# Cross-attention over sixteen batches: the loop over the middle batches is written out, and every wait compares with a constant

## What was changed

The loop becomes a loop of the program that writes the kernel: all turns are written out in each engine's program, and `n` is always a plain number. `wait_alone`, which put an increment of an otherwise unused semaphore behind each wait on a register's value, is gone; a plain wait on a constant stands in its place. The order of the work and the buffers stay as they were.

```diff
-        waits_passed = sem("waits_passed")
...
         def batches(eng, body):
             body(None, None, 0, False)
             body(None, 0, 1, True)
-            with eng.Fori(1, B - 1) as b:
+            for b in range(1, B - 1):
                 body(b - 1, b, b + 1, False)
             body(B - 2, B - 1, None, False)
             body(B - 1, None, None, False)
-
-        def wait_alone(eng, semaphore, value):
-            eng.wait_ge(semaphore, value)
-            if not isinstance(value, int):
-                eng.sem_inc(waits_passed, 1)
...
-                    wait_alone(dve, s_ready, tile_no(n, p, i))
+                    dve.wait_ge(s_ready, tile_no(n, p, i))
```

More of the change, by code:

```diff
@@ L240, in load_input @@
                     if i == 0 and not is_first(n):
-                        wait_alone(sp, xc_split[t], n * DT)
+                        sp.wait_ge(xc_split[t], n * DT)
                     sp.dma_start(raw_input(t, i), (xt if t == "x" else ct)[n, i * P:(i + 1) * P, :]).then_inc(
@@ L256, in load_mask @@
                     if not is_first(n):
-                        wait_alone(sp, masked, tile_no(n - 1, PAIRS - 1, 2 * q + 1))
+                        sp.wait_ge(masked, tile_no(n - 1, PAIRS - 1, 2 * q + 1))
                     sp.dma_start(mask_sb[:, q, :], mask[n, 0, q * P:(q + 1) * P, :]).then_inc(mask_in[q], DMA)
@@ L262, in load_acc @@
                     if not is_first(n):
-                        wait_alone(sp, stored[q], n * DMA)
+                        sp.wait_ge(stored[q], n * DMA)
                     sp.dma_start(acc[:, q, :], x[n, q * P:(q + 1) * P, :]).then_inc(acc_in[q], DMA)
@@ L267, in store @@
                 for q in tiles:
-                    wait_alone(sp, normed, out_no(n, q))
+                    sp.wait_ge(normed, out_no(n, q))
                     sp.dma_start(out[n, q * P:(q + 1) * P, :], acc[:, q, :]).then_inc(stored[q], DMA)
@@ L274, in transpose_probs @@
                     if q == 0 and not (is_first(n) and p < 2):
-                        wait_alone(sp, pv_ready, n * PAIRS + p - 1)
+                        sp.wait_ge(pv_ready, n * PAIRS + p - 1)
                     if q == 0 and is_first(n) and p == 1:
@@ L278, in transpose_probs @@
                     if 2 * q + 1 in POOL_TILES:
-                        wait_alone(sp, *split_done(n, p, 2 * q))
-                    wait_alone(sp, *split_done(n, p, 2 * q + 1))
+                        sp.wait_ge(*split_done(n, p, 2 * q))
+                    sp.wait_ge(*split_done(n, p, 2 * q + 1))
                     sp.dma_start_transpose(
@@ L863, in input_maximum @@
                     if i == 0 and not is_first(n):
-                        wait_alone(dve, bound_multiplied, 3 * n)
-                    wait_alone(dve, xc_in[DT * c + i], (n + 1) * DMA)
+                        dve.wait_ge(bound_multiplied, 3 * n)
+                    dve.wait_ge(xc_in[DT * c + i], (n + 1) * DMA)
                     nc.vector.tensor_reduce(xc_max[t][:, i:i + 1], raw_input(t, i), AXIS.X, ALU.max,
@@ L872, in bound_products @@
                 for t in "xc":
-                    wait_alone(dve, xc_max_taken[t], (n + 1) * DT)
-                wait_alone(dve, bound_summed, bound_no(n - 1))
+                    dve.wait_ge(xc_max_taken[t], (n + 1) * DT)
+                dve.wait_ge(bound_summed, bound_no(n - 1))
                 for c in range(3):
@@ L918, in mask_and_max @@
                     if p == 0 and i == 0:
-                        wait_alone(dve, score_scale_ready, n + 1)
+                        dve.wait_ge(score_scale_ready, n + 1)
                     if p == 0 and i % 2 == 0:
                         dve.wait_ge(mask_in[q], (n + 1) * DMA)
-                    wait_alone(dve, s_ready, tile_no(n, p, i))
+                    dve.wait_ge(s_ready, tile_no(n, p, i))
                     nc.vector.tensor_tensor_reduce(
@@ L975, in take_moments @@
                 for q in range(QT):
-                    wait_alone(dve, stats_done, out_no(n, q))
+                    dve.wait_ge(stats_done, out_no(n, q))
                     nc.vector.bn_aggr(moments[:, q, :], stats[:, q, :]).then_inc(moments_done, 1)
@@ L1196, in scale_input @@
                 for i in tiles:
-                    wait_alone(pool, xc_rounded[t], n * DT + i + 1)
-                    wait_alone(pool, xc_max_taken[t], n * DT + i + 1)
+                    pool.wait_ge(xc_rounded[t], n * DT + i + 1)
+                    pool.wait_ge(xc_max_taken[t], n * DT + i + 1)
                     nc.gpsimd.tensor_scalar(raw_input(t, i), raw_input(t, i), scale[:, c:c + 1], 1.0, ALU.mult,
@@ L1203, in split_input @@
                 for i in tiles:
-                    wait_alone(pool, xc_scaled[t], n * DT + i + 1)
+                    pool.wait_ge(xc_scaled[t], n * DT + i + 1)
                     nc.gpsimd.tensor_tensor(xc16[t][:, i, 1, :], raw_input(t, i), xc16[t][:, i, 0, :],
@@ L1212, in scale_biases @@
                     else:
-                        wait_alone(pool, scale_ready, bound_no(n))
-                        wait_alone(pool, qk_split[w.upper()], n * PAIRS)
+                        pool.wait_ge(scale_ready, bound_no(n))
+                        pool.wait_ge(qk_split[w.upper()], n * PAIRS)
                     nc.gpsimd.tensor_scalar(bias_sb[w][:, :], bias_col[w][:, :], scale[:, c:c + 1], w_scale[w], ALU.mult,
@@ L1219, in negate_max @@
                 for q in queries:
-                    wait_alone(pool, masked, tile_no(n, p, 2 * q + 1))
+                    pool.wait_ge(masked, tile_no(n, p, 2 * q + 1))
                     cut = slice(2 * q, 2 * q + 2)
@@ L1225, in scale_sums @@
             def scale_sums(n, p, j):
-                wait_alone(pool, exp_done, tile_no(n, p, 4 * j + 3))
+                pool.wait_ge(exp_done, tile_no(n, p, 4 * j + 3))
                 cut = slice(4 * j, 4 * j + 4)
@@ L1232, in normalize_probs @@
                 for i in tiles:
-                    wait_alone(pool, p_rounded, tile_no(n, p, i))
+                    pool.wait_ge(p_rounded, tile_no(n, p, i))
                     nc.gpsimd.tensor_scalar(probs[:, i % E_TILES, :], probs[:, i % E_TILES, :],
@@ L1241, in split_probs @@
                     sem_done, count = split_done(n, p, i)
-                    wait_alone(pool, p_normalized, count)
+                    pool.wait_ge(p_normalized, count)
                     nc.gpsimd.tensor_tensor(p16[:, q, a, 1, :], probs[:, i % E_TILES, :], p16[:, q, a, 0, :],
@@ L1249, in add_bo @@
                         pool.wait_ge(bo_ready, 1)
-                    wait_alone(pool, acc_in[q], (n + 1) * DMA)
+                    pool.wait_ge(acc_in[q], (n + 1) * DMA)
                     nc.gpsimd.tensor_tensor(acc[:, q, :], acc[:, q, :], bo_b[:, :], ALU.add).then_inc(bo_added, 1)
```

## The program it belongs to

```python
# q = x: 16 x 512 x 512; k = v = ctx: 16 x 512 x 512; mask: 16 x 1 x 512 x 512, all float32; H, DH = 16, 64
Q = (q @ Wq + bq).reshape(b, s, H, DH).transpose(0, 2, 1, 3)
K = (k @ Wk + bk).reshape(b, s, H, DH).transpose(0, 2, 1, 3)
V = (v @ Wv + bv).reshape(b, s, H, DH).transpose(0, 2, 1, 3)
scores = jnp.einsum('bhqd,bhkd->bhqk', Q, K) / jnp.sqrt(jnp.float32(DH))
scores = scores * mask
attn = jax.nn.softmax(scores, axis=-1)
ctx = jnp.einsum('bhqk,bhkd->bhqd', attn, V)
out = ctx.transpose(0, 2, 1, 3).reshape(b, s, H * DH) @ Wo + bo
x = q + out
return (x - mean(x)) * rsqrt(var(x) + 1e-5) * gamma + beta
```

## Where the time went without the edit

| | |
|---|---|
| time, median of 3 runs | 2252.9 us (2248.44 to 2253.84) |
| the profiled execution's own time | 2253.91 us |
| its span in the profile | 2252.1 us |
| granted clock of PE, mean | 0.979 |
| busy: PE, DVE, ACT, POOL | 94%, 86%, 79%, 46% |
| matmuls, weight loads | 12348, 12348 |
| DMA engines: mean traffic | 161 GB/s |
| instructions in the profile | 46384 |

### One profiled run, no edit

The page is one execution under the profiler, slowest core; times in us unless marked ns, Lnnn a source line. Parts: engine busy times, 40 slices in busy tenths (PEclk is TensorE's granted clock), DMA queues, the critical chain, the costliest instruction groups (busy, mean ns, idle before and its releaser), DMA issues.

```text
span 2252.1 us, 46384 instructions
## 1 busy us (share of the span) xinstructions
PE 2119.7 (94%) x12348; PEld 886.9 (39%) x12348; DVE 1933.0 (86%) x4283; ACT 1782.9 (79%) x3809; POOL 1038.0 (46%) x1576
## 2 busy tenths in 40 slices
PE   2699999999999999999999999999999999999985
PEld 1234444444444344444444444443444434444432
DVE  6779988898988898888989888898988888988882
ACT  3579798887969879697887969788796978879781
POOL 2116263463726436273543726355372634537234
PEclk8799999999999999999999999999999999999997
DMA  6359789697887969789697868969697896968783
GB/s 219 70 118 177 161 155 206 129 191 142 174 182 145 197 131 187 152 168 195 130 196 141 184 145 171 194 133 194 142 183 157 159 203 129 192 140 176 143 157 87
DMA packets 1117594, 363.28 MB, mean 161 GB/s; under 512 B 1073504, under 2 KB 1073504, under 8 KB 1117408
## 3 DMA queue, kind: packets, MB, share of 16 engines
q1 hardware_dynamic: 1114288, 361.58, 78.2%
q10 hardware_dynamic: 3120, 0.01, 0.1%
HBM read 76.30 MB, written 16.78 MB: 41 GB/s over the span
## 4 chain that ended last, share of the span: by engine, by line
PE 75%; issue 8%; POOL 7%; DVE 6%; ACT 2%; DMA 1%; POOLq 0%; DVEq 0%; ACTq 0%; SPq 0%
PE fill_ps L396 17%; PE fill_ps L397 16%; PE fill_ps L398 16%; PE score_ps L449 13%; PE ctx_ps L470 11%; POOL raw L1199 3%; DVE score_ps L923 2%; ACT probs L621 1%; DVE p L937 1%; POOL bk_scaled L1215 1%; DVE small L805 1%; POOL neg_max L1222 1%; DVE k L952 1%; ACT p L635 1%; POOL cT L1205 1%
## 5 line engine op out<-in xcount | busy, mean ns | idle before, releaser
L621 ACT ACTIVATE probs<-score_ps,neg_max 128x512 f32<-128x512 f32 x1024 | 695.8, 693 | 187.3 <-POOL neg_max L1222 181.7
L923 DVE CUSTOM_DVE_ANT_0 score_ps<-score_ps,mask_sb,small 128x512 f32<-128x512 f32 x1024 | 723.6, 753 | 93.6 <-PE score_ps L449 89.6
L635 ACT ACTIVATE p<-probs,inv_sum 128x512 f16<-128x512 f32 x1024 | 675.0, 724 | 132.9 <-DVE inv_sum L931 92.2
L937 DVE SCALAR_TENSOR_TENSOR p<-probs,inv_sum,p 128x512 f16<-128x512 f32 x896 | 677.6, 792 | 47.9 <-issue 38.1
L1222 POOL TENSOR_SCALAR neg_max<-row_max 128x2 f32<-128x2 f32 x512 | 142.4, 278 | 681.1 <-DVE row_max L923 664.7
L449 PE MATMUL score_ps<-k,q 64*128 64x512 f16 x3072 | 397.8, 380 | 15.3 <-ACT probs L621 8.9
L470 PE MATMUL ctx_ps<-pT,v 128*64 128x512 f16 x3072 | 359.8, 384 | 18.6 <-DMA pT<-p 15.6
L1228 POOL TENSOR_SCALAR down_sum<-row_sum 128x4 f32<-128x4 f32 x256 | 67.9, 265 | 393.9 <-ACT probs L621 385.5
L470 PEld LDWEIGHTS ctx_ps<-pT,v 128*64 128x64 f16 x3072 | 165.7, 110 | 205.4 <-issue 72.5
L449 PEld LDWEIGHTS score_ps<-k,q 64*128 64x128 f16 x3072 | 129.9, 94 | 263.8 <-ACT probs L621 80.9
L396 PE MATMUL fill_ps<-wv,cT 128*128 128x512 f16 x512 | 197.4, 385 | 31.6 <-DVE k L952 25.8
(11 more groups left out here) (91 smaller groups left out, 2992.0 us busy)
## 6 DMA issues: line engine op xcount, KB each, us to landing
raw<-in_xt SPq DMA_DIRECT2D x64, 256.0 KB, 3.2
raw<-in_ct SPq DMA_DIRECT2D x64, 256.0 KB, 3.2
mask_sb<-in_mask_Bx1xSxS_fk SPq DMA_DIRECT2D x64, 256.0 KB, 3.2
acc<-in_x SPq DMA_DIRECT2D x64, 256.0 KB, 3.0
out<-acc SPq DMA_DIRECT2D x64, 256.0 KB, 2.4
pT<-p SPq DMA_TRANSPOSE x512, 4.5
wq_staged<-in_L_xattn_Wq SPq DMA_DIRECT2D x4, 512.0 KB, 7.1
wk_staged<-in_L_xattn_Wk SPq DMA_DIRECT2D x4, 512.0 KB, 10.7
```

The source lines that it names most:

```text
L621: nc.scalar.activation(probs[:, i % E_TILES, :], score_ps[:, i % 4, :], ACT.Exp, bias=neg_max[:, p % 2, i:i + 1], accum_out=row_sum[:, p % ...
L635: nc.scalar.activation(p16[:, q, a, 0, :], probs[:, i % E_TILES, :], ACT.Copy, scale=inv_sum[:, p % 2, i:i + 1]).then_inc(p_rounded, 1)
L923: nc.vector.tensor_tensor_reduce(out=score_ps[:, i % 4, :], in0=score_ps[:, i % 4, :], in1=mask_sb[:, q, :], scale=score_scale, scalar=-3. ...
L937: nc.vector.scalar_tensor_tensor(out=p16[:, q, a, 1, :], in0=probs[:, i % E_TILES, :], scalar=inv_sum[:, p % 2, i:i + 1], in1=p16[:, q, a, ...
```

## A guess before measuring

The prediction took TensorE, busy 94% of the span, to set the pace in the middle of the kernel; removing 13 branches at 2.05 us each gave 2252.9 - 26.7 = 2226.2 us, predicted as 2226 us, between 2215 and 2236.

## Measured

Run time went down by 2.2%.

The kernel with everything written out took 2204.0 us (2203.0 to 2204.2, 4 runs) against 2252.9 us before: ratio 0.978, 95% interval 0.977 to 0.980. That is 48.9 us less, where 26.7 us were forecast. The span of the profiled execution fell from 2252.1 to 2202.4 us, by 49.7 us.

What follows compares the result with a forecast made beforehand.

Steps and rivals of the forecast that it cites:

- the branches: At the loop's 13 branches back: each costs TensorE 2.05 us, 26.7 us in all, which goes when the loop is written out.
- VectorE's stop behind each of the 13 branches back: After each branch VectorE stands still 2.9 us on the mean, so it evacuates K late and TensorE waits, 25.8 us in all.
- the turn without a branch back (130.49 us): Time between TensorE's last scores with the loop only entered, set against 132.54 us with a branch back to price the branch.
- only one wait of TensorE returns in every turn, the one for K: In the looped turns, TensorE's only recurring wait is for VectorE's evacuation of K: 13 times, 25.8 us in all.
- The increments behind the waits: Semaphore increments behind the register waits go too, but sit on engines with slack, so nothing was added for them.
- the fetching of instructions: Instruction fetch, 1.37 MB in 167 packets and 0.2% of the DMA engines, will grow but was expected to stay hidden.
- The rival: VectorE and ScalarE stall behind transposes that fill the DMA engines: 57 us, about 2283 us; chance of slower 0.05.

## Afterwards

### Why the prediction was right in direction and too small in size

The prediction was 2226 us (2215 to 2236); the kernel took 2204.0 us, 48.9 us less than the 2252.9 us before. The sum had one term, the branches, and that term was right in kind and nearly in size. What it set at nothing was worth 21.8 us of span.

- **That VectorE's stop behind each of the 13 branches back holds TensorE: right.** TensorE needs a PSUM bank that VectorE frees by evacuating K, right at the start of a turn. Matmul by matmul, the trace of before loses 27.9 us at these 13 places. With the loop kept on VectorE alone it is 27.9 us again; with VectorE alone written out 8.4 us are left, and the kernel took 2222.2 us. This is the largest single cause, 27.9 of 49.7 us of span. The forecast term was 26.7 us.
- **That the turn without a branch back (130.49 us) is what a turn takes once the loop is gone: wrong.** That turn takes 129.23 us after. The difference, 1.26 us in it and 1.0 us on the mean of all 14, was in looped turns with and without a branch, and a comparison of two looped turns cannot show it.
- **That only one wait of TensorE returns in every turn, the one for K: a misreading of the trace before.** In the looped turns the trace has a second one, for ScalarE's exponentials, 14 times, 4.0 us in all. After has 2 of them, 0.5 us. That idle time is less than half of what was lost there (10.9 us), since busy times of matmuls are modelled, and only their starts, set beside those of the kernel after, show the whole.
- **"The increments behind the waits go too, but they are on engines that have slack, so I add nothing for them": this is the step that failed.** GpSimd is busy 46% of the span, and yet it cost 10.9 us, all of it at TensorE's scores of the eighth and last pair of heads. (The page of before had a hint: 7% of the chain that ended last is GpSimd's.) Its extra wait instructions and register arithmetic brought it about 1 us late to an operation on 8 columns, just when VectorE had begun three operations that read two inputs from SBUF. GpSimd was held until their end (1.35 us in place of 0.34), the row maxima were negated late, ScalarE's exponentials came late, and TensorE waited, in each of 14 turns. With GpSimd alone written out this loss was zero and the kernel took 2241.8 us. With all loops gone but the increments kept, 6.8 of the 10.9 us were lost again and the kernel took 2210.9 us.
- **A second loss inside the turn, 3.5 us, was missed too.** It stands at TensorE's scores of the seventh pair of heads, about 23 us ahead of the loss above. It stays with GpSimd or VectorE alone written out (3.2 and 3.4 us) and is absent where VectorE alone is looped, and nearly so with only the increments kept (0.3 us). The traces point at SyncE. In before and in the two kernels that keep the loss, it issues one transpose 0.23 us later against TensorE's matmuls than after does, the transpose lands 0.7 to 0.8 us later, and ScalarE waits 0.6 to 0.8 us for it, in all 14 turns. In the other two, SyncE is 0.14 us late or not at all and ScalarE doesn't wait there. A kernel with SyncE alone written out wasn't tried.
- **TensorE's clock was not in the sum: 5.1 us.** Three stretches of 3.4 us at 1.2 in place of 2.4 GHz, each within 1 us of the end of a wait for K, some 530 us apart. They are in every kernel in which TensorE waits some 2 us at each branch (before; GpSimd alone written out; VectorE alone looped), and in none in which that wait is short or gone. Yet only 3 or 4 of the 13 waits have one. That the waits bring them on is read from this pattern; no run varied it alone.
- **That the fetching of instructions will grow, and stay hidden: right in the main.** Over both queues for instructions it grew from 1.68 to 2.40 MB. The 1.37 MB that the prediction quoted is one of them alone, and that one fell to 0.79 MB. After has no wait for instructions in the middle turns on VectorE, ScalarE, GpSimd or among TensorE's matmuls. What the prediction did not see is that the gap behind a branch is, by the packets in it, a fetch, too. The rival, stalls that make it slower, did not come.

The sum of after against before is then, in span: 27.9 (branches) + 10.9 (GpSimd late) + 3.5 (the second loss inside the turn) + 5.1 (clock) + 1.0 (opening) + 1.2 (end) = 49.6, against 49.7 us. The opening differs by up to 2.2 us between kernels that are equal there, so its share and the end's are not put down to the change.

### What to carry to other kernels

- In this kernel the loop on the engines cost at the branch and at the waits inside a turn. Before it is priced, compare a looped turn with a turn of the same work that is written out in full, not two looped turns with each other.
- "Has slack" is an average. An engine that is half idle is on the path where its one small result is awaited. Here extra wait instructions made it about 1 us late, and that moved it into the shadow of another engine's train of operations. Ask for each thing that the change takes off an engine what that engine does next and who waits for it.
- Where not everything is to be written out, write out the one engine whose branch is awaited: VectorE alone gave 29 of 49 us, and GpSimd alone, whose branch gap is 0.3 us, gave 10.

### What the runs showed of the hardware

**Each gap behind a branch back holds a fetch of instructions.** The queue for instructions in before, in the 3 us of VectorE's gap (374.9 to 377.9 us), and then over nine turns (600 to 1800 us); its columns are packets, MB, share:

```profile
q14 instruction: 2, 0.02, 1.3%
```

```profile
q14 instruction: 99, 0.81, 0.2%
```

Two packets of 8 KB come in the gap; a loop of one turn fetches 11 packets again in each turn. It is so at every branch: each of VectorE's 13 gaps (2.7 to 3.2 us) has two packets of this queue, within 1.3 us of its start, and each of ScalarE's 13 (2.0 to 2.4 us) has one. In those nine turns the other queue for instructions, q8, moves nothing. In the same stretch of after, and then of the kernel with seven turns in the loop and one branch back:

```profile
q8 instruction: 57, 0.93, 0.3%
q14 instruction: 55, 0.45, 0.1%
```

```profile
q8 instruction: 61, 1.00, 0.3%
q14 instruction: 99, 0.81, 0.2%
```

q8 moves only where TensorE's program is long: it has 19 packets in all in the kernels with TensorE in a loop of one turn and 98 or 104 in the others. So I take it for TensorE's. By these counts TensorE never fetched its loop of one turn again, and it had no gap; with seven turns in the loop it fetched, and had a gap of 3.1 us, with one packet of q8 at its start. No run varied the fetch alone: that it is the cause is read from the packets in all these gaps, and from gaps that grow with the length of the loop.

The Trainium skill, page "Runtime: NRT & Kernel Launch", section "Instruction fetch mechanics", says that most engines hold 32 KiB of instructions, TensorE 128 KiB, filled in sequence, and that a taken branch whose target isn't held forces a fetch before execution goes on. The gaps of 2.2 us on ScalarE and 2.9 us on VectorE, and TensorE's at seven turns alone, agree with it; so does GpSimd's, 0.3 us with one turn in the loop and 4.6 us with seven. The Trainium skill, page "Advanced Engine Details and Errata", section "Control Flow Timing", has a compare-and-branch at about 108 ns; that is the branch itself, and 27 times less than the 2.9 us measured on VectorE.

**Writing the loop out can make an engine fetch less.** The total rose (1.68 to 2.40 MB), by what I take for TensorE's queue. But q14, which I take for the other four engines', fell from 167 to 97 packets. With one branch left it was 161, with all turns written out and the increments kept 119. In one middle turn of before these four ran some 1300 instructions, in the same turn of after some 760. The loop was fetched again in each turn, so it saved nothing, and without the register arithmetic and the separate waits the program is shorter.

**Two SBUF inputs on VectorE against GpSimd: it went both ways.** An operation of GpSimd on 8 columns took 1.35 us in place of 0.34, until three operations of VectorE behind one another had ended; where it came first, the three took 2.97 in place of 2.09 us. With VectorE alone written out, its operation that met GpSimd's addition of 1.26 us took 1.5 to 1.8 us in place of 0.75, in all 13 turns behind a branch.
